# Rounded dispatch weights: an exponential on ScalarE replaced by a copy on VectorE

## The chip, the cores and the metric

The kernel runs on all 8 NeuronCores of one Trainium2 chip. Each core computes one of the eight batch elements, and no core waits for another inside the kernel. The time is the device time of the slowest core, in microseconds (us). The engines are called PE (TensorE; PEld its weight loads), DVE (VectorE), ACT (ScalarE), POOL (GpSimd) and SP (SyncE, which issues most transfers).

## What is computed

The input x has 8 batch elements of 512 tokens with 128 channels. It is layer-normalised and goes into an attention block with 16 heads and into a soft mixture of experts with 64 experts of 32 slots; both results are added to x. Only the mixture matters here:

```python
xn = _layernorm(x, axis=-1)
logits = jnp.einsum('bmd,dnp->bmnp', x, phi)           # x is xn here
dispatch = jax.nn.softmax(logits, axis=0)               # over the 8 batch elements
combine = jax.nn.softmax(logits.reshape(bsz, m, n * p), axis=-1).reshape(bsz, m, n, p)
slots = jnp.einsum('bmd,bmnp->bnpd', x, dispatch)
y = jnp.einsum('bnpd,nde->bnpe', slots, W) + b[None, :, None, :]
out = jnp.einsum('bnpd,bmnp->bmd', y, combine)
```

The dispatch softmax runs over the batch, so a core needs the logits of all eight elements. It computes, for each of the seven others, the logit difference to its own element, takes the exponential of it, and sums: the dispatch weight is 1 / (1 + sum of the seven ratios).

## The kernel before, in words

Matrix products are done in a rounded fp32 format (fp32r). To keep accuracy, an operand is split into a rounded half and the rest (names ending in `_h` and `_l`), and a product is three matmuls: high by high, high by low, low by high (`three`, L266 to L270).

The 2048 expert slots are cut into 4 chunks of 512. The steps around the change are these:

- **D0 to D55** (14 per chunk): PE computes logit differences of one other element for one pair of token tiles, six matmuls (L324 to L333), into one of 3 slots of a PSUM ring. The ring is shared by the steps L (own logits), D and A (attention scores, two matmuls, L347). ACT empties a slot: for D with an Exp into one of 4 buffers E (`ratios`, L541 to L546), for A with an Exp into `probs` (L531 to L539). DVE adds E into `acc` (`add_ratios`, L717 to L734; the first of a pair of tiles at L729, the other six at L733).
- **disp0 to disp7** on ACT (two per chunk, `dispatch`, L548 to L559): when the seven ratios of a pair of tiles are summed, ACT takes the logarithm of `acc` in place (L554), then exp(-log) rounded to fp32r into `disp_h` (L558), then exp(-log) in full fp32 in place in `acc` (L559).
- **low0 to low7** on DVE (`dispatch_low`, L775 to L780): the rest of the weights, `acc` minus `disp_h`, rounded, written over `acc` (the tile `disp_l` has the same place, L150).
- **slots0 to slots3** on PE (L382 to L391): the product of the tokens with the weights of a chunk, 12 matmuls, waiting for `disp_low` of its two pairs of tiles. `disp_h` holds one chunk only, so the weights of a chunk may be written only when the slots product of the chunk before has read them. `acc` has two places.
- **y0 to y3** on PE (L393): the experts' products; **C0 to C7** (L435): the combination at the end.

What orders the work is four lists written out by hand, one for each engine (`PE_TEXT`, `ACT_TEXT`, `DVE_TEXT`, `POOL_TEXT`, L72 to L98). Each engine takes its steps in exactly that order and waits on semaphores. These are the waits that matter for the steps above: PE may fill a ring slot only when ACT has read the step three before it in the ring (`ring_slot`, L272); ACT may write an E buffer only when DVE has added the ratio four steps before (L544 and L545); PE may write the PSUM bank shared by slots, y, Y, maxT, maxB and others only when the step before in that bank has been read (`bank_slot`, L278). The parts of the lists around the first two dispatches are:

```
PE:  ... D22 D23 D24 pv6 D25 D26 D27 A14 A15 slots0 D28 ...
ACT: ... D15 A11 D16 disp0 D17 D18 D19 D20 A12 A13 D21 D22 disp1 D23 D24 D25 D26 D27 A14 A15 disp2 ...
DVE: ... D16 D17 D18 D19 D20 max3 own D21 vnorm Y0 low0 low1 D22 D23 D24 max4 D25 max5 D26 ...
```

and later on DVE `D32 slots0 low2 y0 Y1`, `maxT D38 D39 low3 D40 maxB sub0`, `D44 low4 y1`, `sub2 D47 low5 Y2 D48 D49 Y3`, and `AOT low6 proj low7 sub3 slots3`. The copy of the slots products of a chunk from PSUM (`slots_copy`, L782) thus stands in DVE's list ahead of every `low` step of the next chunk.

Of the kernel before, what the change touches and what calls it, by code (L numbers as in the profile page):

```python
# [10 lines left out]
ACT = mybir.ActivationFunctionType  # L11
# [48 lines left out]
def diff_at(c, j, tp):  # L60
    return c * OTHERS * TT // 2 + (2 * j + tp if c == 0 else tp * OTHERS + j)
# [54 lines left out]
BANKS = {s: k for k, s in enumerate(BANK_WORK)}  # L116
# [14 lines left out]
def program(nc, x_own, x_rest, wq_t, wp_t, phi, W, b, out):  # L131
    ctx = ExitStack()
    with ctx:
        def sb(name, shape, dt=F32):
            return ctx.enter_context(nc.sbuf_tensor(name, shape, dt))

        def sem(name):
            return ctx.enter_context(nc.semaphore(name))

        def next_place():  # L140

            return (nc.sbuf_base + ALIGN - 1) // ALIGN * ALIGN
# [4 lines left out]
        at_disp, disp_h = next_place(), sb("disp_h", [P, TT, CW], F32R)  # L147
        qkv = nc.alloc_sbuf_tensor_at("qkv", [P, TT, 3 * C], F32, offset=at_disp)
        at_acc, acc = next_place(), sb("acc", [P, 2, TT, CW])
# [53 lines left out]
        ring_filled, bank_filled, pv_done, comb_done = sem("ring_filled"), sem("bank_filled"), sem("pv_done"), sem("comb_done")  # L203
# [3 lines left out]
        ln_out, disp_high, disp_full, weights_out = sem("ln_out"), sem("disp_high"), sem("disp_full"), sem("weights_out")  # L207
# [4 lines left out]
        wq_out, rms_out, split_out = sem("wq_out"), sem("rms_out"), sem("split_out")  # L212
# [276 lines left out]
        def _(act):  # L489
# [58 lines left out]
            def dispatch(i):  # L548
                c, tp = divmod(i, 2)
                act.wait_ge(sum_out, diff_at(c, OTHERS - 1, tp) + 1)  # L550
                if i == 0:
                    act.wait_ge(rms_out, 8)
                part = acc[:, c % 2, 2 * tp:2 * tp + 2, :]
                nc.scalar.activation(part, part, ACT.Ln).then_inc(ln_out, 1)  # L554
                act.wait_ge(ln_out, i + 1)
                if c > 0:
                    act.wait_ge(bank_filled, BANKS["slots", c - 1] + 1)
                nc.scalar.activation(disp_h[:, 2 * tp:2 * tp + 2, :], part, ACT.Exp, scale=-1.0).then_inc(disp_high, 1)  # L558
                nc.scalar.activation(part, part, ACT.Exp, scale=-1.0).then_inc(disp_full, 1)  # L559

            def own_high():
# [30 lines left out]
            for step in ACT_PLAN:  # L592
                name, n = step
                if name == "phi":
                    phi_high(n)
                if name == "xT":
                    tokens_high(step)
                if name == "qkv":
                    qkv_copy(step)
                if name == "values":  # L600
                    values()
                if name == "stackT":
                    stack_copy(step)
                if name == "L":
                    keep_logits(step)
                if name == "A":
                    probabilities(step)
                if name == "D":
                    ratios(step)
                if name == "own":  # L610
                    own_high()
                if name == "disp":
                    dispatch(n)
                if name == "yT":
                    heads_out(n)
                if name == "rmsS":
                    rms_seed()
                if name == "squares":
                    value_squares()
                if name == "comb":  # L620
                    combine_weights(n)

        @block.vector
        def _(dve):
# [150 lines left out]
            def dispatch_low(i):  # L775
                c, tp = divmod(i, 2)
                t = slice(2 * tp, 2 * tp + 2)
                dve.wait_ge(disp_full, i + 1)
                nc.vector.tensor_tensor(disp_l[:, c % 2, t, :], acc[:, c % 2, t, :], disp_h[:, t, :].bitcast(F32),  # L779
                                        ALU.subtract).then_inc(disp_low, 1)  # L780

# [58 lines left out]
            for step in DVE_PLAN:  # L840
# [31 lines left out]
                if name == "low":  # L872
                    dispatch_low(n)
# [75 lines left out]
```

## Time and profile before

| what | us |
| --- | --- |
| time, median of 3 runs | 175.29 |
| lowest and highest of these runs | 175.23, 175.44 |
| profiled execution, its own time: the span from first to last instruction on the slowest core (core 6) | 176.5 |
| spans of the other cores in it | 173.4 to 175.1 |
| busy in the profiled execution: PE | 166.2 |
| DVE | 142.4 |
| ACT | 139.5 |
| POOL | 14.8 |

The profile is of one execution, the runs are others; for the profiled one the page gives the span as its time and nothing around it. Busy time counts an engine's own instructions, not its waits. PE's matmuls overlap, so that a stretch in which PE is busy throughout is one in which one matmul always follows another. In a timeline row the first number is the start, the second the duration, and what stands in square brackets is how long the engine was idle ahead of it and what ended that.

### The profile page before, as it was taken

Reading aid. Unit: us, or ns where it says so; the run is one execution under the profiler, and the core shown is the slowest. Engines: PE = TensorE matmul, PEld = TensorE weight load, DVE = VectorE, ACT = ScalarE, POOL = GpSimd, SP = SyncE. Lnnn points to the kernel's source line nnn. Section 1 sums busy time; section 2 is a strip of 40 time slices with the busy share of each in tenths; the row PEclk is TensorE's granted clock in tenths of the full one; section 3 lists DMA queues with packets and bytes.
Section 4 is the critical chain, followed back from the end, with each engine's and each line's share of the span. In section 5 each row is a group of like instructions: output and inputs, shape, how many; then the busy total and the mean of one; then the engine's idle time right before and its main releaser. Section 6 shows DMA issues by size and latency. Waiting matters only on the chain.

```text
span 176.5 us, 2854 instructions; the slowest of 8 cores (173.4 to 176.5 us)
## 1 busy us (share of the span) xinstructions
PE 166.2 (94%) x1020; PEld 122.2 (69%) x1020; DVE 142.4 (81%) x242; ACT 139.5 (79%) x154; POOL 14.8 (8%) x31
## 2 busy tenths in 40 slices
PE   6619999989999999999999999999999999999994
PEld 6407888765555876676785855866865588899893
DVE  2538399999998999599999759789899859997414
ACT  2313598999999979999998988999979995799400
POOL 4242700054200000000000000000000000000000
PEclk9985898999999989999999999999999999998999
DMA  5999800000003900000000006000006000000002
GB/s 163 159 345 173 151 21 4 0 0 0 0 6 126 340 9 0 6 0 0 0 0 0 4 0 238 0 4 2 0 4 238 0 0 0 4 2 4 0 0 59
DMA packets 5293, 9.09 MB, mean 51 GB/s; under 512 B 416, under 2 KB 3232, under 8 KB 4768
## 3 DMA queue, kind: packets, MB, share of 16 engines
q1 hardware_dynamic: 5136, 8.72, 18.0%
q10 hardware_dynamic: 144, 0.20, 0.3%
q8 instruction: 8, 0.13, 0.3%
q14 instruction: 5, 0.04, 0.1%
HBM read 8.65 MB, written 0.26 MB: 51 GB/s over the span
## 4 chain that ended last, share of the span: by engine, by line
PE 89%; DMA 5%; DVE 2%; ACT 1%; SPq 1%; issue 1%
PE ring L268 16%; PE ring L270 15%; PE ring L269 15%; PE pvb L369 9%; PE ring L447 6%; DMA W_sb<-x_rest 5%; PE ring L355 3%; PE ring L319 3%; PE ring L321 3%; PE bank L388 2%; PE ring L317 2%; PE pvb L447 2%; PE bank L401 2%; PE bank L389 2%; PE bank L390 2%; PE bank L295 1%
## 5 line engine op out<-in xcount | busy, mean ns | idle before, releaser
L546 ACT ACTIVATE E<-ring 128x1024 f32<-128x1024 f32 x56 | 55.8, 1031 | 7.2 <-PE ring L270 6.1
L733 DVE SCALAR_TENSOR_TENSOR acc<-E,acc 128x1024 f32<-128x1024 f32 x48 | 58.0, 1220 | 3.8 <-ACT E L546 3.2
L268 PE MATMUL ring<-phi_h,xT_h 128*128 128x512 f32 x112 | 46.3, 413 | 0.1
L270 PE MATMUL ring<-phi_h,xT_l 128*128 128x512 f32 x112 | 44.4, 396 | 0.0
L269 PE MATMUL ring<-phi_l,xT_h 128*128 128x512 f32 x112 | 44.3, 395 | 0.0
L539 ACT ACTIVATE probs<-ring 128x1024 f32<-128x1024 f32 x32 | 31.5, 1034 | 2.5 <-PE ring L355 2.1
L268 PEld LDWEIGHTS ring<-phi_h,xT_h 128*128 128x128 f32 x112 | 21.4, 191 | 8.9 <-issue 3.3
L270 PEld LDWEIGHTS ring<-phi_h,xT_l 128*128 128x128 f32 x112 | 21.4, 191 | 4.7
L269 PEld LDWEIGHTS ring<-phi_l,xT_h 128*128 128x128 f32 x112 | 21.4, 191 | 3.7
L369 PE MATMUL pvb<-probs,V 128*32 128x512 f32 x128 | 16.8, 608 | 0.0
L447 PE MATMUL ring<-y,LT 128*128 128x129 f32 x96 | 13.7, 283 | 0.0
L491 ACT ACTIVATE LT<-ring 128x1024 f32<-128x1024 f32 x8 | 8.1, 1023 | 6.3 <-PE ring L321 6.1
L447 PEld LDWEIGHTS ring<-y,LT 128*128 128x128 f32 x96 | 12.5, 199 | 0.0
L779 DVE TENSOR_TENSOR disp_l<-acc,disp_h 128x1024 fp32r<-128x1024 f32 x8 | 9.8, 1219 | 1.2 <-ACT acc L559 1.2
L319 PE MATMUL ring<-xT_l,phi_h 128*128 128x512 f32 x16 | 7.4, 465 | 3.0 <-DVE xT_l L664 3.0
L819 DVE TENSOR_TENSOR LT<-LT,top 128x2048 f32<-128x2048 f32 x4 | 9.1, 2285 | 0.0
L317 PE MATMUL ring<-xT_h,phi_h 128*128 128x512 f32 x16 | 7.3, 459 | 1.9 <-ACT xT_h L491 1.9
L587 ACT ACTIVATE LT<-LT 128x2048 f32<-128x2048 f32 x4 | 7.6, 1906 | 1.7 <-DVE LT L819 1.7
L634 DVE BATCH_NORM_STATS2 stats<-W_sb 128x6 f32<-128x128 f32 x28 | 6.0, 277 | 3.4 <-DMA W_sb<-x_rest 3.4
L355 PEld LDWEIGHTS ring<-stackT 32*128 32x128 f16 x64 | 1.7, 91 | 10.2 <-ACT E L546 6.2
L558 ACT ACTIVATE disp_h<-acc 128x1024 fp32r<-128x1024 f32 x8 | 8.5, 1061 | 0.3
L899 POOL TENSOR_TENSOR rstd<-rstd,minus_half 128x4 f32<-128x4 f32 x8 | 8.4, 1051 | 0.6
(125 smaller groups left out, 228.0 us busy)
## 6 DMA issues: line engine op xcount, KB each, us to landing
W_sb<-W SPq DMA_DIRECT2D x4, 1024.0 KB, 6.3
W_sb<-x_rest SPq DMA_DIRECT2D x7, 256.0 KB, 11.4
acc<-phi SPq DMA_DIRECT2D x4, 256.0 KB, 5.5
y<-b SPq DMA_DIRECT2D x4, 256.0 KB, 9.7
x<-x_own SPq DMA_DIRECT2D x1, 256.0 KB, 2.7
out<-x SPq DMA_DIRECT2D x4, 64.0 KB, 1.6
work<-wq_t ACTq DMA_DIRECT2D x1, 192.0 KB, 9.5
wp<-wp_t SPq DMA_DIRECT2D x1, 64.0 KB, 11.3
```

The costliest lines, as they stand in the source:

```text
L268: nc.tensor.matmul(dst, st_h, mv_h, start=True, stop=False)
L269: nc.tensor.matmul(dst, st_h, mv_l, start=False, stop=False)
L270: return nc.tensor.matmul(dst, st_l, mv_h, start=False, stop=True)
L317: nc.tensor.matmul(dst[:, n, :], phi_h[:, s], xT_h[:, 0, :], start=True, stop=False)
L319: nc.tensor.matmul(dst[:, n, :], phi_h[:, s], xT_l[:, 0, :], start=False, stop=False)
L369: last = nc.tensor.matmul(pvb[PAD * j:PAD * (j + 1), :], V1[:, kt, at:at + PAD], probs[:, probs_at(2 * u + j // 2), (j % 2) * NT:(j % 2 + ...
L447: last = nc.tensor.matmul(comb_out(t), LT[:, u, t * P:(t + 1) * P], y[:, u, :], start=u == 0, stop=u == ST - 1)
L539: nc.scalar.activation(probs[:, probs_at(a), :], src, ACT.Exp, scale=SCALE).then_inc(ring_read, 1)
L546: nc.scalar.activation(E[:, d % E_RING, :], src, ACT.Exp).then_inc(ring_read, 1)
L733: nc.vector.scalar_tensor_tensor(out=dst, in0=E[:, d % E_RING, :], scalar=MOST, in1=dst, op0=ALU.min, op1=ALU.add).then_inc(sum_out, 1)
L779: nc.vector.tensor_tensor(disp_l[:, c % 2, t, :], acc[:, c % 2, t, :], disp_h[:, t, :].bitcast(F32), ALU.subtract).then_inc(disp_low, 1)
L819: nc.vector.tensor_tensor(part, part, max_all.unsqueeze(1).to_broadcast([P, SUB, NT]), ALU.subtract).then_inc(shift_out, 1)
```

## The change

In `dispatch` on ACT the second of the three activations is gone, with the two waits in front of it. In `dispatch_low` on DVE a copy from `acc` (after the full weights are there) to `disp_h`, which rounds, is put ahead of the subtraction, with the two waits that ACT had and a wait for the copy's own end. The four lists are as they were.

```diff
             def dispatch(i):
                 c, tp = divmod(i, 2)
                 act.wait_ge(sum_out, diff_at(c, OTHERS - 1, tp) + 1)
-                if i == 0:
-                    act.wait_ge(rms_out, 8)
                 part = acc[:, c % 2, 2 * tp:2 * tp + 2, :]
                 nc.scalar.activation(part, part, ACT.Ln).then_inc(ln_out, 1)
                 act.wait_ge(ln_out, i + 1)
-                if c > 0:
-                    act.wait_ge(bank_filled, BANKS["slots", c - 1] + 1)
-                nc.scalar.activation(disp_h[:, 2 * tp:2 * tp + 2, :], part, ACT.Exp, scale=-1.0).then_inc(disp_high, 1)
                 nc.scalar.activation(part, part, ACT.Exp, scale=-1.0).then_inc(disp_full, 1)
...
                 dve.wait_ge(disp_full, i + 1)
+                if i == 0:
+                    dve.wait_ge(rms_out, 8)
+                if c > 0:
+                    dve.wait_ge(bank_filled, BANKS["slots", c - 1] + 1)
+                nc.vector.tensor_copy(disp_h[:, t, :], acc[:, c % 2, t, :]).then_inc(disp_high, 1)
+                dve.wait_ge(disp_high, i + 1)
                 nc.vector.tensor_tensor(disp_l[:, c % 2, t, :], acc[:, c % 2, t, :], disp_h[:, t, :].bitcast(F32),
                                         ALU.subtract).then_inc(disp_low, 1)
```

## Rows read from the trace of the kernel before

**Rows 1.** The page's head and its engine table: busy us, share, instructions.
```profile
span 176.5 us, 2854 instructions; the slowest of 8 cores (173.4 to 176.5 us)
...
PE 166.2 (94%) x1020; PEld 122.2 (69%) x1020; DVE 142.4 (81%) x242; ACT 139.5 (79%) x154; POOL 14.8 (8%) x31
```

**Rows 2.** The chain of waits that ended last, by engine.
```profile
PE 89%; DMA 5%; DVE 2%; ACT 1%; SPq 1%; issue 1%
```

**Rows 3.** Busy time by stretch: length, each engine (instructions), clock, DMA share, GB/s.
```profile
66.48:94.81 28.33, 28.33 (x141) 19.93 (x140) 25.45 (x27) 27.05 (x29) 0.00 (x0) 1.00 0.00 1
94.81:99.27 4.46, 4.46 (x24) 2.40 (x23) 4.10 (x4) 3.69 (x5) 0.00 (x0) 0.81 0.02 4
99.28:156.60 57.32, 57.32 (x408) 40.41 (x407) 49.31 (x55) 51.26 (x54) 0.00 (x0) 1.00 0.10 38
```

**Rows 4.** Groups: busy us, mean ns of one, idle before and what ended it.
```profile
L779 DVE TENSOR_TENSOR disp_l<-acc,disp_h 128x1024 fp32r<-128x1024 f32 x8 | 9.8, 1219 | 1.2 <-ACT acc L559 1.2
...
L558 ACT ACTIVATE disp_h<-acc 128x1024 fp32r<-128x1024 f32 x8 | 8.5, 1061 | 0.3
```

**Rows 5.** Timeline of ACT at the end of the first dispatch.
```profile
70.21 1.04 ACT L559 ACTIVATE acc<-acc 128x1024 f32<-128x1024 f32 x1
71.16 1.01 ACT L546 ACTIVATE E<-ring 128x1024 f32<-128x1024 f32 x1
```

**Rows 6.** Timeline of DVE: a cast and the subtraction that reads its result.
```profile
27.15 0.69 DVE L713 CAST probs<-work 128x1024 f16<-128x1024 f32 x1
27.87 1.23 DVE L715 TENSOR_TENSOR probs<-work,probs 128x1024 f16<-128x1024 f32 x1
```

**Rows 7.** Timeline of DVE, 72 to 85 us, and ACT's Exp of D21.
```profile
72.27 1.23 DVE L733 SCALAR_TENSOR_TENSOR acc<-E,acc 128x1024 f32<-128x1024 f32 x1 [2.10 <-ACT E L546]
...
77.53 1.03 ACT L546 ACTIVATE E<-ring 128x1024 f32<-128x1024 f32 x1
...
78.97 0.69 DVE L729 TENSOR_SCALAR acc<-E 128x1024 f32<-128x1024 f32 x1
...
81.15 1.21 DVE L779 TENSOR_TENSOR disp_l<-acc,disp_h 128x1024 fp32r<-128x1024 f32 x1
82.70 1.23 DVE L779 TENSOR_TENSOR disp_l<-acc,disp_h 128x1024 fp32r<-128x1024 f32 x1 [0.34 <-ACT acc L559]
83.84 1.22 DVE L733 SCALAR_TENSOR_TENSOR acc<-E,acc 128x1024 f32<-128x1024 f32 x1
```

**Rows 8.** Timeline of ACT's D26, and of PE's A14 and A15.
```profile
85.35 1.03 ACT L546 ACTIVATE E<-ring 128x1024 f32<-128x1024 f32 x1
...
86.60 0.39 PE L355 MATMUL ring<-stackT 32*128 32x512 f16 x4
```

**Rows 9.** Timeline: DVE's sum D51, and ACT's D55, which waited for it.
```profile
150.94 1.21 DVE L733 SCALAR_TENSOR_TENSOR acc<-E,acc 128x1024 f32<-128x1024 f32 x1
...
152.25 1.03 ACT L546 ACTIVATE E<-ring 128x1024 f32<-128x1024 f32 x1 [0.82 <-DVE acc L733]
```

**Rows 10.** Timeline: a DVE result early on, and PE's matmul that waited for it.
```profile
12.35 0.66 DVE L664 TENSOR_TENSOR xT_l<-bank,xT_h 128x512 fp32r<-128x512 f32 x1
...
13.07 0.80 PE L319 MATMUL ring<-xT_l,phi_h 128*128 128x512 f32 x1 [3.04 <-DVE xT_l L664]
```

**Rows 11.** Timeline of DVE: three of its waits for PE after 100 us.
```profile
104.43 0.69 DVE L791 TENSOR_TENSOR y<-bank,y 128x512 f32<-128x512 f32 x1 [1.43 <-PE bank L401]
...
144.93 0.31 DVE L739 COPY Y<-bank 128x144 f32<-128x144 f32 x1 [1.81 <-PE bank L379]
...
160.22 0.69 DVE L828 TENSOR_TENSOR x<-bank,x 128x512 f32<-128x512 f32 x1 [0.83 <-PE bank L432]
```

**Rows 12.** Timeline of DVE at the maxima, and PE's first weight load of slots1.
```profile
115.12 0.69 DVE L806 TENSOR_REDUCE row_max<-bank 128x4 f32<-128x512 f32 x1 [1.27 <-PE bank L409]
...
121.30 0.68 DVE L814 COPY top<-bank 128x512 f32<-128x512 f32 x1
...
122.75 0.19 PEld L388 LDWEIGHTS bank<-disp_h,xn_split 128*128 128x128 f32 x1 [0.23 <-issue]
```

## The prediction
> **What bounds the kernel now.** I read the page's head and engine table first, then the chain of waits, then busy time by stretch, then the rows around each dispatch. The profiled span is 176.5 us on core 6, with VectorE (DVE) busy 81% [rows 1]. The chain that ended last is TensorE (PE) for 89% of the span [rows 2]. The stretches show it more sharply: from 66.48 us on, PE is busy 28.33 of 28.33 us, 4.46 of 4.46 and 57.32 of 57.32, while DVE and ScalarE (ACT) are not [rows 3]. All eight dispatches lie after 66 us. So nothing that ACT or DVE finishes sooner can make PE do its list sooner, unless the granted clock moves; and whatever makes PE wait, by however little, stays in the time, since there is no gap further on to swallow it.
>
> **What is taken away.** Eight ACT instructions of 1.061 us, 8.5 us busy [rows 4]. In the queue one such Exp is worth 0.95 us from start to start (70.21 to 71.16) [rows 5]. ACT ends each dispatch 0.95 us sooner, 7.6 us in all. ACT feeds PE by emptying the ring, and a full PE gains nothing from a ring emptied sooner: I cost the removal at 0 us. It does shorten what DVE waits for: the three waits of the subtraction for the full weights, 1.2 us together [rows 4].
>
> **What is put in.** Eight DVE copies, 128x1024 fp32, SBUF to SBUF, output rounded. The nearest row is the cast of the score split, same shape, at 0.69 us, and a subtraction that reads its result starts 0.72 us after the cast started (27.15 to 27.87) [rows 6]. I take 0.72 us for each dispatch, 5.8 us on DVE. The bounds: without the in-engine wait, neighbours overlap by 0.09 (82.70 plus 1.23, next start 83.84 [rows 7]), so the copy would cost 0.60; if the copy ran at the rate of the subtraction, it would cost 1.22 [rows 4].
>
> The three waits that move to DVE cost nothing by themselves. The one on the eighth step of the head norms is for DVE's own early work. The one on the slots products of the chunk before is behind DVE's own copy of those slots, which stands ahead of it in the written order. The one on the copy's own end is inside the 0.72. But DVE executes in order, so each copy also delays the ratio sums queued behind it, and ACT waits for a sum four steps back before it may write that E buffer again; PE waits for ACT to empty a ring slot.
>
> *First and second dispatch, 81 to 84 us.* Before, the sum D17 waited 2.10 us for ACT, which was busy with the first dispatch; D21 started at 78.97, 0.41 after its Exp ended (77.53 plus 1.03) [rows 7]. With ACT 0.95 sooner, DVE catches up with ACT, and D21 starts at about 78.6, 0.37 sooner. The first subtraction's place moves from 81.15 to 80.78. From there on: copy 0.72, subtraction 1.14 from start to start, copy 0.72, subtraction 1.14, and D22 starts at 84.50 where it was 83.84 [rows 7]. The old wait of 0.34 before the second subtraction is gone (its Exp now ends near 81.7), and that is counted in this sum. D22 ends at 85.72. ACT's D26 needs that buffer. It started at 85.35 [rows 8]; ACT answered a sum 0.10 after its end (150.94 plus 1.21, then 152.25 [rows 9]), so D26 now starts at 85.82 and ends at 86.85. The second of the two score steps that PE starts at 86.60 (A14 and A15, four matmuls [rows 8]) needs the slot that D26 empties. PE answered a releaser about 0.06 after its end (12.35 plus 0.66, then 13.07 [rows 10]), which gives 86.91: **PE loses 0.3 us**. The slots products behind A15 need the second subtraction, now at 84.64: no wait. DVE's lateness itself ends at D32, where it waited for ACT anyway; the 0.3 on PE stays.
>
> *Third dispatch.* 0.72 against a wait of 1.43 for the expert products that follows: 0 [rows 11]; uncovered it would be 0.72. *Fourth.* DVE picks up from PE at 115.12, then runs without a gap through the subtraction to the copy of the maxima, 121.30 plus 0.68 [rows 12]. PE's slots1 reuses that bank and starts its load at 122.75 [rows 12]: a margin of 0.77, of which the copy takes 0.72. What is left is about PE's answering time: 0 to 0.05 us. *Fifth and sixth.* DVE is late by about 0.9 and then meets its wait of 1.81 for the last head products [rows 11]: 0. *Seventh and eighth.* The 0.72 fits in the wait of 0.83 before the projection is added [rows 11]; the last subtraction then ends some 0.5 later, while PE is still on the first half of slots3: 0. Here, too, ACT is sooner by 0.95.
>
> **Sum.** Lost on PE: 0.3 plus at most 0.05; gained: 0. The profiled execution would go from 176.5 to 176.8. The median of the runs, 175.29, is 1.2 below that span; I carry the difference over: **175.6 us**. Over the bounds of the copy, two of which stand ahead of D22: 0.60 gives 0.24 less, that is 0.06 us lost, 175.35; 1.22 gives 1.06 more at A15 (1.36), 0.5 at slots1 and about 0.2 at the second head products, 2.1 in all, 177.4. A measurement of this kernel can tell about 0.2%, 0.35 us, from no change; the sum lies just inside it.
>
> One rule speaks to the size of the term. In the row, a dependent subtraction starts 0.72 after its cast [rows 6], and an unrelated neighbour would by the overlap start 0.60 after it. The Trainium skill (VectorE: DVE Perf Modes, The DRAIN you can't avoid) states that a semaphore between two VectorE operations costs nothing extra, since the pipeline empties anyway; by it each copy would cost the 0.60, and the time would be 175.35. The row disagrees by 0.12 a pair, so the sum goes by 0.72.
>
> **The rivals.**
> *Slower: the two copies ahead of D22 cost more than I take.* Place: D22, D26, A15. From 0.75 a copy on, the loss passes 0.35 us, and each further 0.1 on a copy is 0.2 on PE. For it: A15 has only 0.23 between D26's end (86.38) and its start, so that everything beyond it lands in the time; the copy's shape has no exact row; at 115 to 122 us the same extra uses up the margin of 0.05. Against it: the cast's row fits. With 0.85 a copy: 0.3 plus 0.26 plus 0.15, 176.0; at the far end 177.4. Chance 0.33.
> *No loss: the pair costs 0.60.* For it: the overlap of neighbours; against it: the row of the pair. 175.35, chance 0.12.
> *The clock.* The granted clock was 0.81 for 4.46 us and 1.00, the 2.4 GHz level, before and after it [rows 3]; one such stretch more or fewer is 4.46 times 0.19, 0.85 us. ACT's work falls by 8.5 us and DVE's grows by 5.8, and PE's instructions stay the same, so nothing in the rows says that a stretch comes or goes. One fewer: 175.6 less 0.85, 174.75, the only way to faster, chance 0.10; one more: 176.45, chance 0.10.
> That the change does not do what it says has no chance: the instruction is simply gone from ACT's list.
>
> **How the numbers follow.** The forecast (a loss of 0.2 to 0.35) has 0.35; with the 0.12 of no loss, same is 0.47. Slower is 0.33 plus 0.10. Faster is 0.10. The likeliest case gives 175.6. Both signs of the clock and the dearer copies make the range: 175.0 leaves out most of the faster case, 176.6 leaves out the copies at over about 0.97 us; 175.0 to 176.6. The forecast's own range is 175.45 to 175.65.
>
> **What would show it.** In the changed profile: ACT's group for the rounded half gone, a DVE group of eight near 0.69 us; the wait of the subtraction for ACT gone and D22 starting some 0.66 later against D21's old place; ACT's E group with a wait on the ratio sums near 86 us; PE with its one new gap, about 0.3 us, ahead of the score steps A15 and none or under 0.1 at slots1. Wrong would be: a copy above 0.75 us, a gap on PE elsewhere, no gap at all, or a changed set of stretches at 0.81.

## The result, and the profile after

The change made the kernel slower by a third of a per cent: a median of 175.84 us over 19 runs, against 175.36 for the kernel before in the same comparison. The ratio is 1.0033, with a 95% interval of 1.0018 to 1.0049, that is 0.3 to 0.9 us. The forecast was 175.6, a loss of 0.3 us that just fits inside what counts as no change. The measured time lies in the range that the rivals opened, 175.0 to 176.6, and outside the forecast's own, 175.45 to 175.65: the case next to it, slower by over 0.2%, is the one that came.

The profiled execution after took 173.6 us, less than the 176.5 before [rows 1]. The two had different clocks: the cores after were granted 1.00 from 66 us to the end, where core 6 of the execution before had stretches at 0.81 [rows 3]. So spans are not compared here. What can be compared is the time that PE takes for the same part of its list at one clock. From the first matmul of A12 to the first of C7, a stretch that holds all eight `low` steps of DVE, core 3 of the execution before, at full clock, needed 94.66 us (75.74 to 170.40; core 1, the other one at full clock, 94.63), and core 0 after 95.11 (73.92 to 169.04); all eight cores after lie between 95.07 and 95.16. This part, called PE's list below, has grown by **0.44 us**. From the first matmul of C7 to the end it is 4.6 to 4.8 us in both executions.

The head of the page after, its engine table and its chain by engine:

```profile
span 173.6 us, 2854 instructions; the slowest of 8 cores (171.6 to 173.6 us)
...
PE 163.1 (94%) x1020; PEld 119.3 (69%) x1020; DVE 147.4 (85%) x250; ACT 133.1 (77%) x146; POOL 14.8 (9%) x31
...
PE 81%; DVE 10%; DMA 5%; SPq 1%; ACT 1%; issue 1%; DVEq 0%
```

ACT has eight instructions fewer and 6.4 us less to do, DVE eight more and 5.0 more; the chain runs through DVE for 10% of the span, where it was 2% [rows 2]. The groups of the two sides of the change, with the sums and the Exps that feed them (line numbers of the changed kernel; L728 was L733, L780 was L779):

```profile
L728 DVE SCALAR_TENSOR_TENSOR acc<-E,acc 128x1024 f32<-128x1024 f32 x48 | 58.0, 1220 | 1.9 <-ACT E L546 1.2
L546 ACT ACTIVATE E<-ring 128x1024 f32<-128x1024 f32 x56 | 56.6, 1033 | 9.8 <-PE ring L270 7.4 <-DVE acc L728 1.9
...
L780 DVE TENSOR_TENSOR disp_l<-acc,disp_h 128x1024 fp32r<-128x1024 f32 x8 | 9.8, 1225 | 0.3
...
L778 DVE CAST disp_h<-acc 128x1024 fp32r<-128x1024 f32 x8 | 5.5, 683 | 0.0
```

The copy takes 0.683 us. The subtraction's 1.2 us of waiting for ACT [rows 4] is gone. In its place ACT's Exps wait 1.9 us for DVE's sums, where before only the 0.82 of [rows 9] was such a wait. The first two dispatches on DVE, from D21 to D22:

```profile
77.25 0.69 DVE L724 TENSOR_SCALAR acc<-E 128x1024 f32<-128x1024 f32 x1
...
79.43 0.68 DVE L778 CAST disp_h<-acc 128x1024 fp32r<-128x1024 f32 x1
80.14 1.22 DVE L780 TENSOR_TENSOR disp_l<-acc,disp_h 128x1024 fp32r<-128x1024 f32 x1
81.28 0.68 DVE L778 CAST disp_h<-acc 128x1024 fp32r<-128x1024 f32 x1
82.00 1.23 DVE L780 TENSOR_TENSOR disp_l<-acc,disp_h 128x1024 fp32r<-128x1024 f32 x1
83.14 1.22 DVE L728 SCALAR_TENSOR_TENSOR acc<-E,acc 128x1024 f32<-128x1024 f32 x1
```

D22 starts 5.89 us after D21; before it was 4.87 (83.84 less 78.97 [rows 7]). What follows from it on ACT, D26 and then D27:

```profile
84.46 1.02 ACT L546 ACTIVATE E<-ring 128x1024 f32<-128x1024 f32 x1 [0.82 <-DVE acc L728]
85.72 1.03 ACT L546 ACTIVATE E<-ring 128x1024 f32<-128x1024 f32 x1 [0.23 <-DVE acc L728]
```

D22 ends at 84.36 and D26 starts at 84.46: a wait that the Exp of D26 did not have before [rows 8]. PE's weight loads show where this arrives: the two halves of the score pair A14 and A15, the first load of slots1, and the load in the middle of slots3.

```profile
85.22 0.09 PEld L355 LDWEIGHTS ring<-stackT 32*128 32x128 f16 x2 [0.35 <-issue]
85.53 0.09 PEld L355 LDWEIGHTS ring<-stackT 32*128 32x128 f16 x2 [0.22 <-ACT E L546]
...
121.07 0.19 PEld L388 LDWEIGHTS bank<-disp_h,xn_split 128*128 128x128 f32 x1 [0.24 <-DVE top L815]
...
160.98 0.19 PEld L388 LDWEIGHTS bank<-disp_h,xn_split 128*128 128x128 f32 x1 [0.28 <-DVE disp_l L780]
```

The four matmuls of A14 and A15 were one group of 0.39 us [rows 8]; now A15 comes 0.31 after A14, and the same group reads 0.70 (first row below). The load of slots1 now waits for the copy of the maxima, and slots1 starts about 0.02 later behind the matmuls ahead of it than on core 3 before. In the middle of slots3 the load waits for the last subtraction, which ended at 160.93 (second row), and the matmuls behind it are 0.11 late. 0.31, 0.02 and 0.11 make up the 0.44 us of PE's list.

```profile
85.23 0.70 PE L355 MATMUL ring<-stackT 32*128 32x512 f16 x4
...
159.70 1.23 DVE L780 TENSOR_TENSOR disp_l<-acc,disp_h 128x1024 fp32r<-128x1024 f32 x1
```

Four of the kernels below ran first on a chip where the mean granted clock of a core was only 0.82 to 0.95 (the kernel before took 188.76 us there, the four 188.68 to 189.57), so those times are not compared, and the same kernels were timed again on other chips.

### The profile page after: what moved, and what is told of

Its sections match the earlier page's. It is cut to its first block, busy times and chain, and to the rows that moved or that the text cites. A ratio compares the mean times of both kernels' runs of the same rounds, so it can differ in the third digit from the quotient of the medians.

```text
span 173.6 us, 2854 instructions; the slowest of 8 cores (171.6 to 173.6 us)
## 1 busy us (share of the span) xinstructions
PE 163.1 (94%) x1020; PEld 119.3 (69%) x1020; DVE 147.4 (85%) x250; ACT 133.1 (77%) x146; POOL 14.8 (9%) x31
## 4 chain that ended last, share of the span: by engine, by line
PE 81%; DVE 10%; DMA 5%; SPq 1%; ACT 1%; issue 1%; DVEq 0%
PE ring L268 15%; PE ring L270 14%; PE ring L269 14%; PE pvb L369 9%; PE ring L447 5%; DMA W_sb<-x_rest 5%; PE ring L355 3%; PE bank L388 2%; PE bank L401 2%; PE pvb L447 2%; PE bank L390 2%; PE bank L389 2%; DVE probs L710 1%; PE bank L295 1%; DVE xn_other L644 1%; PE ring L319 1%
## 5 line engine op out<-in xcount | busy, mean ns | idle before, releaser
L546 ACT ACTIVATE E<-ring 128x1024 f32<-128x1024 f32 x56 | 56.6, 1033 | 9.8 <-PE ring L270 7.4
L728 DVE SCALAR_TENSOR_TENSOR acc<-E,acc 128x1024 f32<-128x1024 f32 x48 | 58.0, 1220 | 1.9 <-ACT E L546 1.2
L268 PE MATMUL ring<-phi_h,xT_h 128*128 128x512 f32 x112 | 45.7, 408 | 0.0
L270 PE MATMUL ring<-phi_h,xT_l 128*128 128x512 f32 x112 | 43.8, 391 | 0.0
L269 PE MATMUL ring<-phi_l,xT_h 128*128 128x512 f32 x112 | 43.7, 390 | 0.0
L447 PE MATMUL ring<-y,LT 128*128 128x129 f32 x96 | 13.2, 275 | 0.0
L447 PEld LDWEIGHTS ring<-y,LT 128*128 128x128 f32 x96 | 11.9, 192 | 0.0
L780 DVE TENSOR_TENSOR disp_l<-acc,disp_h 128x1024 fp32r<-128x1024 f32 x8 | 9.8, 1225 | 0.3
L552 ACT ACTIVATE acc<-acc 128x1024 f32<-128x1024 f32 x8 | 8.5, 1057 | 0.6 <-DVE acc L728 0.6
L554 ACT ACTIVATE acc<-acc 128x1024 f32<-128x1024 f32 x8 | 8.5, 1061 | 0.3
```

The source lines that it names most:

```text
L268: nc.tensor.matmul(dst, st_h, mv_h, start=True, stop=False)
L269: nc.tensor.matmul(dst, st_h, mv_l, start=False, stop=False)
L270: return nc.tensor.matmul(dst, st_l, mv_h, start=False, stop=True)
L447: last = nc.tensor.matmul(comb_out(t), LT[:, u, t * P:(t + 1) * P], y[:, u, :], start=u == 0, stop=u == ST - 1)
L546: nc.scalar.activation(E[:, d % E_RING, :], src, ACT.Exp).then_inc(ring_read, 1)
L728: nc.vector.scalar_tensor_tensor(out=dst, in0=E[:, d % E_RING, :], scalar=MOST, in1=dst, op0=ALU.min, op1=ALU.add).then_inc(sum_out, 1)
```

## The experiments

The theory: the loss is those three waits on PE, each at a place where DVE's lateness exceeds a margin, and nothing else; ACT's shorter list by itself gives nothing. The rivals: the loss is DVE's load as such, so that every copy costs its share wherever it stands; ACT's relief (the Exp that it no longer runs) gained something and the copies took more; the clock did it.

Six kernels were tried. Where a kernel has two expectations, the first is that of the run on the chip named above, and the second that of the run whose numbers are given. All ratios are to the kernel before on the same chip, with 95% intervals. PE's list is the time from the first matmul of A12 to the first of C7 at full clock, and the last column the time from the first matmul of A14 to the first of A15; both are medians of eight cores.

| kernel | ratio to the kernel before | PE's list, us | A14 to A15, us |
| --- | --- | --- | --- |
| before (core 3) | | 94.66 | 0.01 |
| the change | 1.0033 [1.0018, 1.0049] | 95.10 | 0.31 |
| D22, D23 ahead of low1 | 1.0015 [0.9995, 1.0035] | 94.80 | 0.01 |
| ACT rounds in 1, 3, 7 | 1.0005 [0.9987, 1.0023] | 94.68 | 0.01 |
| copy twice in dispatch 1 | 1.0063 [1.0041, 1.0085] | 95.82 | 1.04 |
| copy twice in dispatch 5 | 1.0023 [1.0003, 1.0042] | 95.10 | 0.31 |
| ACT's relief alone | 1.0013 [0.9990, 1.0036] | 94.63 | 0.01 |
| copy added, no relief | 1.0086 [1.0055, 1.0116] | 95.86 | 0.62 |

**The order of DVE's list.** Two sums are put ahead of low1, the copy and the subtraction of the second dispatch:

```diff
-    Y0 low0 low1 D22 D23 D24 max4 D25 max5 D26 D27 D28 max6 D29 D30 D31 D32 slots0 low2 y0 Y1 D33 D34 max7 D35
+    Y0 low0 D22 D23 low1 D24 max4 D25 max5 D26 D27 D28 max6 D29 D30 D31 D32 slots0 low2 y0 Y1 D33 D34 max7 D35
```

> The changed kernel with one edit in DVE's list: D22 and D23 stand ahead of low1. Theory (the loss is three waits on PE, 0.31 us at A15, 0.03 at slots1 and 0.13 at slots3): D26's buffer is free in time, the gap ahead of A15 goes, the other two stay, and the time is 0.16 us above the kernel before (ratio 1.0009). Rival one (each copy costs its share wherever it stands, 0.06 us): still about 0.5 us above the kernel before (1.003), with or without the gap. Rival two (the clock): the difference to the kernel before follows the granted clock of the runs and not the list.

> The changed kernel with D22 and D23 ahead of low1 in DVE's list, timed again on a less throttled chip. Theory: on cores at full clock PE has no gap ahead of A15 (0.31 us in the changed kernel), 0.02 at slots1 and 0.11 in the middle of slots3 as there: 0.13 us above the kernel before (ratio 1.0007). Rival (each copy costs its share of 0.44 us wherever it stands): 1.0025.

The gap ahead of A15 is gone: the group of four score matmuls is back at 0.39 us. The loads of slots1 and in the middle of slots3 still wait, 0.24 and 0.28. PE's loads and matmuls of the reordered kernel:

```profile
120.97 0.19 PEld L388 LDWEIGHTS bank<-disp_h,xn_split 128*128 128x128 f32 x1 [0.24 <-DVE top L815]
...
160.87 0.19 PEld L388 LDWEIGHTS bank<-disp_h,xn_split 128*128 128x128 f32 x1 [0.28 <-DVE disp_l L780]
```
```profile
85.41 0.39 PE L355 MATMUL ring<-stackT 32*128 32x512 f16 x4
```

All eight copies are still there, and PE's list is 0.30 shorter than in the changed kernel, 0.14 above the kernel before: the rest is 0.02 and 0.11. The time, 1.0015, agrees, but its interval also holds the rival's 1.0025; it is the trace that decides here. That the gap follows the order of DVE's list while the clock stays at full also speaks against the clock.

**ACT rounds where a margin was missed.** In dispatches 1, 3 and 7 (`ON_ACT`) the Exp on ACT is back, in the five others DVE copies:

```diff
+                if i in ON_ACT:
+                    if i == 1:
+                        act.wait_ge(rms_out, 8)
+                    if c > 0:
+                        act.wait_ge(bank_filled, BANKS["slots", c - 1] + 1)
+                    nc.scalar.activation(disp_h[:, 2 * tp:2 * tp + 2, :], part, ACT.Exp, scale=-1.0).then_inc(act_high, 1)
...
-                if c > 0:
-                    dve.wait_ge(bank_filled, BANKS["slots", c - 1] + 1)
-                nc.vector.tensor_copy(disp_h[:, t, :], acc[:, c % 2, t, :]).then_inc(disp_high, 1)
-                dve.wait_ge(disp_high, i + 1)
+                if i not in ON_ACT:
+                    if c > 0:
+                        dve.wait_ge(bank_filled, BANKS["slots", c - 1] + 1)
+                    nc.vector.tensor_copy(disp_h[:, t, :], acc[:, c % 2, t, :]).then_inc(disp_high, 1)
+                    dve.wait_ge(disp_high, sum(k not in ON_ACT for k in range(i + 1)))
```

> The changed kernel with ACT rounding as before in dispatches 1, 3 and 7 and DVE copying in the five others. Theory: no wait is left at A15, slots1 and slots3, and the time is that of the kernel before within 0.1 us (0.9995 to 1.0005), with five copies still on DVE. Rival one (each copy costs its share): 0.3 us above (1.0018).

> ACT rounds in dispatches 1, 3 and 7, DVE copies in the five others, timed again. Theory: none of the three gaps on PE, the time of the kernel before within 0.1 us (0.9995 to 1.0005). Rival (each copy costs its share): 0.28 us above (1.0016).

None of the three waits is left: the four score matmuls are one group of 0.39 us again, the load of slots1 waits for no DVE result, and the one in the middle of slots3 does not wait.

```profile
85.47 0.39 PE L356 MATMUL ring<-stackT 32*128 32x512 f16 x4
...
120.99 0.19 PEld L389 LDWEIGHTS bank<-disp_h,xn_split 128*128 128x128 f32 x1 [0.23 <-issue]
...
160.65 0.19 PEld L389 LDWEIGHTS bank<-disp_h,xn_split 128*128 128x128 f32 x1
```

PE's list is that of the kernel before to 0.02 us. Five copies, 3.6 us on DVE at 0.72 each, cost PE no more than that. The time, 1.0005, agrees, but here too the interval also holds the rival's 1.0016, and PE's list decides.

**One copy twice.** The same extra 0.72 us on DVE, in one kernel in dispatch 1 (`twice` is `(1,)`), in another in dispatch 5 (`(5,)`):

```diff
+                if i in twice:
+                    nc.vector.tensor_copy(disp_h[:, t, :], acc[:, c % 2, t, :]).then_inc(copied, 1)
+                    dve.wait_ge(copied, twice.index(i) + 1)
                 nc.vector.tensor_copy(disp_h[:, t, :], acc[:, c % 2, t, :]).then_inc(disp_high, 1)
```

> The changed kernel with the copy of dispatch 1 made twice, one after the other, each with its wait: 0.72 us more on DVE ahead of D22. Theory: the gap ahead of A15 grows by just that, from 0.31 to 1.03 us, the others stay; 1.16 us above the kernel before (1.0066). Rival (the loss is DVE's load, 5.8 us of copies for 0.44 us): 0.05 us more than the changed kernel (1.0028).

> The changed kernel with the copy of dispatch 5 made twice: the same 0.72 us more on DVE, but ahead of its wait for the last head products. Theory: hidden, the gaps are those of the changed kernel, 0.44 us above the kernel before (1.0025). If place did not matter it would cost what the doubled copy of dispatch 1 costs (1.0066).

In dispatch 1 the gap grows from 0.31 to 1.04 us, by the whole 0.73, and PE's list by 0.72; the interval around the ratio of 1.0063 holds the theory's 1.0066 and excludes the rival's 1.0028. PE's matmuls of the score pair in that kernel:

```profile
86.19 0.39 PE L355 MATMUL ring<-stackT 32*128 32x512 f16 x2
87.23 0.39 PE L355 MATMUL ring<-stackT 32*128 32x512 f16 x2 [0.66 <-ACT E L546]
```

In dispatch 5 nothing grows, and the interval excludes the 1.0066 that it would cost if the place did not matter. DVE's wait for the last head products took the extra copy up: 0.98 us in the changed kernel, 0.26 here. First the changed kernel's row on DVE, then the rows with the doubled copy:

```profile
143.27 0.31 DVE L734 COPY Y<-bank 128x144 f32<-128x144 f32 x1 [0.98 <-PE bank L379]
```
```profile
138.77 0.68 DVE L780 CAST disp_h<-acc 128x1024 fp32r<-128x1024 f32 x1
139.49 0.69 DVE L782 CAST disp_h<-acc 128x1024 fp32r<-128x1024 f32 x1
...
143.66 0.31 DVE L734 COPY Y<-bank 128x144 f32<-128x144 f32 x1 [0.26 <-PE bank L379]
```

**The relief without the copy.** The kernel before with one Exp fewer and no copy. It leaves out the full weights, the third activation, so that the subtraction works on the logarithm:

```diff
-                nc.scalar.activation(part, part, ACT.Exp, scale=-1.0).then_inc(disp_full, 1)
...
-                dve.wait_ge(disp_full, i + 1)
+                dve.wait_ge(disp_high, i + 1)
```

> The kernel before without the full Exp on ACT and with nothing added on DVE: the full weights are left out, and the subtraction reads the logarithm in their place. Theory (PE is full, ACT's 0.95 us a dispatch are worth nothing): within 0.1 us of the kernel before (ratio 0.9995 to 1.0005), no new wait on PE. Rival (the removal gained something and the copy took more than that): faster by over 0.3 us (below 0.998).

> The kernel before without the full Exp on ACT and with nothing added on DVE (the full weights are left out; the subtraction reads the logarithm in their place), timed on a less throttled chip. Theory: ACT's 0.95 us a dispatch are worth nothing to a full PE, within 0.1 us of the kernel before (0.9995 to 1.0005). Rival (the removal gained, and the copy cost more than that): below 0.998.

PE's list is 94.63 us, the same as the 94.63 and 94.66 of the two cores before, and the time is not faster: 1.0013, with an interval that holds 1 and excludes the rival's 0.998. ACT's 0.95 us in each of eight dispatches are worth nothing alone.

**The copy without the relief.** The kernel before with the copy added and both Exps kept:

```diff
                 dve.wait_ge(disp_full, i + 1)
+                if c > 0:
+                    dve.wait_ge(bank_filled, BANKS["slots", c - 1] + 1)
+                nc.vector.tensor_copy(disp_h[:, t, :], acc[:, c % 2, t, :]).then_inc(copied, 1)
+                dve.wait_ge(copied, i + 1)
```

> The kernel before with both Exps kept on ACT and the copy done on DVE as well, over the same values: the cost of the copy without ACT's relief. Theory: the relief had a use only through DVE, which got the full weights sooner; without it D22 comes 0.1 us later still and PE waits about 0.4 us at A15, 0.03 at slots1 and about 0.4 at slots3 (the last subtraction starts when ACT's third function ends): 0.9 us above the kernel before (1.005). Rival (the copy's price is the same with and without the relief): 0.5 us above (1.003).

> The kernel before with both Exps kept on ACT and the copy made on DVE as well, timed on a less throttled chip. Theory: without the relief DVE gets the full weights 0.95 us later; on cores at full clock PE waits 0.36 us at A15 (as the throttled job showed on its faster die), 0.02 at slots1, and about 0.4 in the middle of slots3, since the last subtraction starts only when ACT's third function of the last dispatch ends; 0.8 us above the kernel before (1.0045). Rival (the copy's price is the same with and without the relief): 0.44 us above (1.0025).

The direction is the theory's, the size was set too low: 0.62 us at A15 where 0.36 was expected, 0.56 in the middle of slots3 where about 0.4 was; PE's list is 1.20 us longer than before. The ratio is 1.0086, and its interval excludes the theory's 1.0045 as well as the rival's 1.0025. PE's matmuls of A14 and A15 show the first (0.64 on this core), its weight load in the middle of slots3 the second:

```profile
85.86 0.39 PE L355 MATMUL ring<-stackT 32*128 32x512 f16 x2
86.50 0.39 PE L355 MATMUL ring<-stackT 32*128 32x512 f16 x2 [0.26 <-ACT E L546]
```
```profile
162.34 0.19 PEld L388 LDWEIGHTS bank<-disp_h,xn_split 128*128 128x128 f32 x1 [0.71 <-DVE disp_l L783]
```

On DVE the stretch from D21 to D22 is no longer than in the changed kernel:

```profile
78.21 0.68 DVE L729 TENSOR_SCALAR acc<-E 128x1024 f32<-128x1024 f32 x1
...
84.11 3.73 DVE L733 SCALAR_TENSOR_TENSOR acc<-E,acc 128x1024 f32<-128x1024 f32 x3
```

D22 starts 5.90 us after D21, as there (5.89). But D21 itself starts only 7.65 us ahead of A14 (85.86 less 78.21), in the changed kernel 7.98 (85.23 less 77.25): DVE is 0.33 later before it comes to the copies, and by that the gap at A15 is larger (0.64 on this core against 0.31). So ACT's relief is worth nothing alone, but 0.76 us beside the copy (1.20 less 0.44): it is what keeps DVE from waiting for ACT on top of its longer list.

No version is faster than the kernel before, and none has a shorter list on PE.

## Why the prediction came out as it did

- *What bounds the kernel.* Right: taking work off ACT does not shorten PE's list, and in every experiment the change of that list lies within the interval of the time.
- *What is taken away is worth 0, and shortens what DVE waits for.* Right on both counts, by the relief alone and by the copy without it. D21 was to come 0.37 sooner; against A14 it came 0.35 sooner (7.98 ahead of it, before 7.63 [rows 7, rows 8]).
- *The copy at 0.72 us.* Right: 0.683 us busy, and 0.71 to 0.72 from its start to that of the subtraction (79.43 to 80.14, 81.28 to 82.00). The rule of the Trainium skill weighed there (VectorE: DVE Perf Modes, The DRAIN you can't avoid) and these rows differ, and the rows decide. The doubled copy, too, starts its second half 0.72 after the first (138.77 to 139.49), where the copy of the slots and an unrelated cast behind it are 0.60 apart (first two rows below; on DVE after). By the rule, as an estimate from the 0.12 a pair, A15 would have lost 0.24 less; it lost 0.31.

```profile
99.79 0.68 DVE L785 COPY slots_sb<-bank 128x512 f32<-128x512 f32 x1
100.39 0.69 DVE L778 CAST disp_h<-acc 128x1024 fp32r<-128x1024 f32 x1
101.11 1.23 DVE L780 TENSOR_TENSOR disp_l<-acc,disp_h 128x1024 fp32r<-128x1024 f32 x1
102.73 0.69 DVE L792 TENSOR_TENSOR y<-bank,y 128x512 f32<-128x512 f32 x1 [0.39 <-PE bank L401]
```

- *First and second dispatch: 0.3 us at A15.* Right in place, way and size: D22 at 5.90 after D21 was worked out and 5.89 measured, the gap 0.31.
- *Third: hidden.* Right; 0.39 of its wait is left (last row above; on core 0 before, at full clock there, the wait was 1.12 and not the 1.43 of [rows 11]). *Fourth: 0 to 0.05 at slots1.* Right, 0.02. *Fifth and sixth: hidden.* Right, 0.98 of the wait is left.
- *Seventh and eighth: 0.* **This step failed**: 0.11 us in the middle of slots3. It said that the last subtraction ends while PE is still on the first half of slots3, and it was read on core 6, whose clock was 0.81 from 156.6 to 165.2 us. PE reached the second half late there: the last subtraction ended at 162.30 and PE's load for the second half began at 163.47, a margin of 1.17. Timelines of core 6 before:

```profile
161.07 1.23 DVE L779 TENSOR_TENSOR disp_l<-acc,disp_h 128x1024 fp32r<-128x1024 f32 x1 [0.15 <-ACT acc L559]
...
163.47 0.22 PEld L388 LDWEIGHTS bank<-disp_h,xn_split 128*128 128x128 f32 x1
```

  On a core at full clock the execution before already shows a narrow margin. The same on core 0 before, with DVE's wait for the projection ahead of it:

```profile
158.11 0.69 DVE L828 TENSOR_TENSOR x<-bank,x 128x512 f32<-128x512 f32 x1 [0.26 <-PE bank L432]
159.52 1.23 DVE L779 TENSOR_TENSOR disp_l<-acc,disp_h 128x1024 fp32r<-128x1024 f32 x1 [0.72 <-ACT acc L559]
...
160.86 0.19 PEld L388 LDWEIGHTS bank<-disp_h,xn_split 128*128 128x128 f32 x1
```

  The wait that the copy was to fit into is 0.26 here, and not the 0.83 of [rows 11]. The subtraction ended at 160.75 and the load began at 160.86: 0.11 to spare, and the load, not the matmul at 161.09, is what waits. In the changed kernel it is the other way round: the subtraction ends at 160.93, and the load waits for it until 160.98.
- *The sum.* 0.3 to 0.35 was predicted, the trace has 0.44 and the runs 0.3 to 0.9. With the missed 0.11 in it, the sum would have lain above the 0.35 us that a measurement can tell, and the likeliest case would have been slower. The rival of dearer copies has the outcome, but not the cause: the copies were as cheap as taken, and the excess came at slots3, not at A15. Two smaller sums are off and move nothing: a copy at 1.22 adds 1.00 at A15 and not 1.06 (twice 1.22 less 0.72), and by its own terms the upper end of the range leaves out copies above about 1.05 us, not 0.97.
- *The clock.* It differed between the two profiled executions, but it is not the loss: PE's list at full clock has the whole 0.44. How the stretches at 0.81 come about was not tried.

## What to carry to other kernels

Where one engine's list is full, moving work off another engine gains nothing by itself, and moving it onto a third costs what exceeds the slack at each place where that engine hands over; so look for the places, not for the load. Here eight equal copies cost 0.31 us at one place, 0.02 and 0.11 at two others, and nothing elsewhere. Read each margin on the core and at the clock at which it is narrowest, and at the weight load, which waits before the matmul does; a written order can often be changed so that the sums others wait for go first, as D22 ahead of low1 did.

## What the runs showed that was not expected

A short stall of PE showed here neither as idle time nor as a wait of its matmuls. In the changed kernel the stretch with the gap of 0.31 us reads full, and so does the one around it. Busy time by stretch after (length, then PE, PEld, DVE, ACT, POOL, clock):

```profile
85.10:86.00 0.90, 0.90 (x6) 0.33 (x6) 0.87 (x2) 0.67 (x2) 0.00 (x0) 1.00 0.00 0
86.00:150.00 64.00, 64.00 (x398) 44.13 (x398) 59.04 (x65) 55.25 (x58) 0.00 (x0) 1.00 0.09 34
```

A matmul's record here lasts 0.39 us where the next starts after 0.23, so it covers a stall; of the 1.04 us from A14 to A15 with the doubled copy, only 0.66 appear as idle. Start-to-start times and the waits of the weight loads show it. "Busy throughout" in [rows 3] was therefore weaker evidence than the prediction took it for, though here it held: with ACT relieved and nothing added, PE's list got no shorter.
